# Two PSUM banks for the spread of B and two for the other products, in place of one and three

**Profile.** How to read it: one execution, slowest core, us unless ns; L and a number is a source line. 1 busy time by engine, 2 the same in 40 slices (tenths; PEclk the granted TensorE clock), 3 DMA queues, 4 the chain that set the end, 5 groups by cost and what they waited for, 6 DMA issues and landing times. The chain is left out here.

```text
span 328.6 us, 4162 instructions
## 1 busy us (share of the span) xinstructions
PE 290.6 (88%) x852; PEld 137.8 (42%) x853; DVE 287.0 (87%) x473; ACT 236.0 (72%) x644; POOL 243.2 (74%) x174
## 2 busy tenths in 40 slices
PE   2993599998999899979999989997999997986992
PEld 2841444343335344434443533454443533452552
DVE  2536999999999999999999999999999999554584
ACT  2419689999989989759868989574897672703550
POOL 4030299999999999849999999984999985692000
PEclk9998589999999999979999999999999999997999
DMA  7500402322223113211213412331113220001001
GB/s 194 163 0 9 155 33 56 105 65 68 61 65 103 66 64 94 75 60 45 83 37 92 122 59 62 84 96 34 33 64 92 71 96 0 2 2 32 0 0 37
DMA packets 14857, 21.18 MB, mean 64 GB/s; under 512 B 1639, under 2 KB 6123, under 8 KB 14830
## 3 DMA queue, kind: packets, MB, share of 16 engines
q1 hardware_dynamic: 14830, 20.90, 21.5%
HBM read 19.71 MB, written 1.18 MB: 64 GB/s over the span
## 5 line engine op out<-in xcount | busy, mean ns | idle before, releaser
L541 POOL TENSOR_TENSOR prod<-hs,C_sb 128x1024 f32<-128x1024 f32 (+1 forms) x64 | 147.7, 2324 | 31.9 <-DVE hs L913 31.7
L913 DVE TENSOR_TENSOR_SCAN hs<-dA,Dps 128x512 f32<-128x512 f32 x128 | 148.4, 1199 | 0.0
L1167 PE MATMUL Yps<-prod,ident 128*128 128x512 f32 x256 | 121.0, 602 | 0.7 <-POOL prod L541 0.2
L655 ACT ACTIVATE dA<-delta,A 128x511 f32<-128x511 f32 x128 | 84.3, 719 | 9.4 <-DVE hs L913 4.6
L879 DVE TENSOR_TENSOR Dps<-dx,Bps 128x512 f32<-128x512 f32 x128 | 80.9, 676 | 0.6 <-PE Bps L1178 0.5
L1167 PEld LDWEIGHTS Yps<-prod,ident 128*128 128x128 f32 x256 | 48.1, 192 | 56.0 <-issue 46.4
L1178 PE MATMUL Bps<-bc,selB 96*128 96x512 bf16 x64 | 25.1, 392 | 18.4 <-DVE Dps L879 10.5
L839 ACT ACTIVATE ew<-G,w 128x128 f32<-128x128 f32 x104 | 28.2, 406 | 12.2 <-issue 10.8
L1294 PE MATMUL G<-M,h2T 128*128 128x512 f32 x64 | 32.6, 623 | 1.6 <-issue 0.9
L1232 PE MATMUL G<-hT,Wc 128*128 128x512 f32 (+3 forms) x64 | 28.6, 592 | 0.0
L1329 PE MATMUL G<-W,h2T 128*128 128x512 f32 x52 | 26.6, 591 | 0.0
(11 more groups left out here) (167 smaller groups left out, 397.6 us busy)
## 6 DMA issues: line engine op xcount, KB each, us to landing
C_sb<-rows_dram SPq DMA_DIRECT2D x64, 256.0 KB, 3.1
x_sb<-in_x SPq DMA_DIRECT2D x4, 256.0 KB, 5.3
out<-x_sb SPq DMA_DIRECT2D x3, 256.0 KB, 2.3
W<-in_W SPq DMA_DIRECT2D x1, 576.0 KB, 6.4
wm<-in_wmod SPq DMA_DIRECT2D x1, 384.0 KB, 3.5
Win<-in_W_in SPq DMA_DIRECT2D x1, 256.0 KB, 4.3
ew<-in_VgT SPq DMA_DIRECT2D x1, 256.0 KB, 5.8
out<-x_sb SPq DMA_DIRECT2D x2, 128.0 KB, 2.5
```

What stands on the lines that cost most here:

```text
L541: pool.tensor_tensor(prod[:, s % NPB, 0:halves], hs[:, s % NHB, 0:halves], C_sb[:, s % NC].unsqueeze(1).to_broadcast([P, halves, T]), ALU. ...
L655: act.activation(dA[:, s % ND, h, 1:T], delta[:, q % 2, h, 1:T], ACT.Exp, scale=A[:, h, n:n + 1]).then_inc(dA_half if h == 0 else dA_ready, 1)
L913: vec.tensor_tensor_scan(hs[:, s % NHB, h], dA[:, s % ND, h], Dps[:, h], 0.0, ALU.mult, ALU.add).then_inc(scan_done, 1)
L1167: mm = pe.matmul(Yps[:, h], ident[:, :], prod[:, s % NPB, h], start=False, stop=(n == NS - 1))
```

**Old kernel.**

- median of 3 runs: 331.85 us (330.28 to 332.84)
- profiled execution, its own time: 330.5 us, span 328.6 us
- DVE (VectorE) busy: 287.0 us, 87%
- PE (TensorE) busy: 290.6 us, 88%
- POOL (GpSimd) busy: 243.2 us, 74%
- ACT (ScalarE) busy: 236.0 us, 72%

**Computes.**

```python
h = _layernorm(x) * (1 + ca) + sa
x = x + ga * mamba(h)
h = _layernorm(x) * (1 + cb) + sb
x = x + gb * ffn(h)

# mamba
x_main, z = split(h @ W_in)
x_conv = silu(causal_depthwise_conv(x_main))
delta_raw, B_in, C_in = split(x_conv @ W_x)
delta = softplus(delta_raw * dt_w + dt_b)
dA  = exp(delta[..., None] * A)                 # A = -exp(A_log)
dBx = (delta * x_conv)[..., None] * B_in[:, :, None, :]
h_t = dA_t * h_{t-1} + dBx_t                    # scan over the 512 tokens
y_t = einsum('bdn,bn->bd', h_t, C_t)            # sum over the 16 states
y = (y + D * x_conv) * silu(z) @ W_out

# ffn
w = gate(x)     # residual norms of 8 subspaces, softmax, threshold, top 2
out = x @ Wp.T + bp + einsum('te,teo->to', w, einsum('ti,eoi->teo', x, We) + be)
```

**Modification.**

`NBK`, the number of banks that the spread of B takes by turns, goes from 1 to 2, and `NG`, the number of banks of all other products, from 3 to 2. In the tail the expert product `pe_c21` of the last batch is written to the second bank of `Bps` in place of a bank of `G`. The tables of places are new throughout: most pieces, all sums and all spreads stand elsewhere. HEAD and TAIL, which are plain lists, stay. The arithmetic is the same. The diff, without most of the tables' lines:

```diff
@@ FRONT @@
-        "vec_ln1": -2.42, "act_rstd1": -2.31, "vec_shift1": 0.86, "norm1": 1.30, "pe_xT": 1.31, "act_hT": 1.89,
-        "pe_x0": 2.42, "pe_x1": 2.90, "act_x0": 3.40, "act_x1": 3.41, "pe_ssm": 4.67, "act_rows": 5.99, "pe_raw": 6.58,
...
-        "sp_rows": 9.56, "soft_sum0": 9.64, "act_soft1": 9.69, "soft_correct1": 9.70, "soft_add0": 9.79,
-        "soft_sum1": 9.80, "soft_add1": 10.08, "act_z0": 10.56, "act_z1": 10.57, "act_mid": 11.25, "vec_low": 11.26,
...
+        "vec_ln1": -2.99, "act_rstd1": -1.86, "vec_shift1": -1.22, "norm1": -1.21, "pe_xT": 1.96, "act_hT": 1.97,
+        "pe_x0": 2.31, "pe_x1": 2.40, "act_x0": 3.70, "act_x1": 3.71, "pe_ssm": 5.29, "act_rows": 5.49, "sp_rows": 6.12,
...
+        "act_mid": 9.46, "delta_x0": 9.70, "soft_add1": 9.71, "delta_x1": 10.03, "act_z0": 10.08, "vec_low": 10.90,
+        "pe_z1": 10.99, "act_z1": 13.98
...
-        "pe_x0": -5.64, "pe_x1": -4.97, "act_x0": -3.75, "act_x1": -3.24, "pe_ssm": -1.91, "act_rows": -1.35,
...
-        "act_soft1": 0.65, "soft_correct1": 0.66, "pe_z0": 0.90, "pe_z1": 1.23, "act_z0": 1.24, "act_z1": 1.25,
...
+        "pe_x0": -6.37, "act_x0": -5.31, "pe_x1": -3.87, "act_x1": -2.01, "pe_ssm": -2.00, "act_rows": -1.55,
...
+        "act_soft1": 1.07, "pe_z0": 1.55, "act_z0": 1.56, "soft_correct0": 1.67, "soft_correct1": 1.80, "vec_low": 2.37,
+        "soft_sum0": 3.84, "soft_add0": 3.85, "delta_x0": 4.42, "pe_z1": 4.59, "act_z1": 5.53, "soft_sum1": 6.72,
...
@@ BACK, its last batch @@
-        "act_sqrt": 11.37, "act_base": 11.59, "vec_gate1": 12.12, "act_gexp": 12.31, "pe_c00": 12.74,
-        "vec_ranka": 12.87, "count_ties": 12.88, "vec_rankb": 13.39, "vec_gate2": 13.40, "pe_c01": 14.12,
-        "act_c00": 14.20, "act_c01": 14.31, "pe_c10": 14.73, "pe_c11": 14.87, "pe_c20": 15.07, "pe_c21": 15.08,
-        "pe_c30": 15.09, "pe_c31": 15.10, "act_c10": 15.13, "sum0": 15.36, "act_c11": 15.44, "sum1": 15.45,
-        "act_c20": 15.47, "act_c21": 15.48, "act_c30": 15.49, "sum2": 15.51, "act_c31": 15.52, "sum3": 15.53,
...
+        "act_sqrt": 10.36, "act_base": 10.37, "vec_ranka": 11.67, "count_ties": 11.80, "vec_gate1": 12.10,
+        "act_gexp": 12.11, "pe_c00": 12.14, "vec_rankb": 12.56, "vec_gate2": 12.57, "pe_c01": 12.58, "act_c00": 12.81,
+        "act_c01": 12.91, "pe_c10": 13.64, "pe_c11": 13.65, "pe_c20": 13.71, "act_c10": 14.17, "act_c11": 14.18,
+        "act_c20": 14.36, "pe_c21": 14.80, "act_c21": 14.81, "sum0": 15.14, "sum1": 15.15, "sum2": 15.29,
+        "pe_c30": 15.50, "pe_c31": 15.51, "act_c30": 15.52, "act_c31": 15.53, "sum3": 15.54, "sum_s": 15.55,
...
 SETUP = {
-    "pe_V0": 0.03, "pe_V1": 0.04, "vec_V": 0.05, "pe_z0": 0.81, "split_b0": 0.87, "split_b1": 0.88,
-    "split_b2": 0.89, "pe_z1": 1.36, "act_z0": 1.39, "act_z1": 1.96, "split_b3": 5.95
+    "pe_V0": 0.02, "split_b0": 0.54, "split_b1": 0.69, "pe_V1": 0.79, "vec_V": 0.80, "split_b2": 1.38,
+    "pe_z0": 2.22, "act_z0": 2.23, "pe_z1": 3.46, "act_z1": 3.81, "split_b3": 5.32
 }
@@ SUM (steps from a scan to its sum; mean 2.1 before, 2.5 after) and SPREAD (mean 0.4 both) @@
-    1.29, 2.55, 1.92, 2.79, 2.85, 1.91, 1.67, 1.82, 3.13, 2.21, 2.93, 3.16, 2.80, 2.93, 1.99, 1.72,
...
+    1.66, 2.90, 1.96, 3.56, 2.62, 2.79, 2.56, 2.52, 2.53, 1.59, 3.57, 3.08, 3.18, 2.45, 3.14, 2.42,
...
@@ banks @@
-NG = 3
+NG = 2
...
-        ND, NHB, NPB, NBK, NC = 4, 4, 4, 1, 5
+        ND, NHB, NPB, NBK, NC = 4, 4, 4, 2, 5
...
-                    if q != NB - 1 or (j, i) in ((2, 1), (3, 0)):
+                    if q != NB - 1 or (j, i) == (3, 0):
                         shared_banks[(f"pe_c{j}{i}", q)] = (ew_ready, scaled(q, j, i))
...
-            return (Yps[:, i], Dps[:, i], Bps[:, 0], Yps[:, 0])[j]
+            return (Yps[:, i], Dps[:, i], Bps[:, i], Yps[:, 0])[j]
```

More of the change, by code:

```diff
@@ L58 @@
     {
[6 rows of a table removed]
-    }, {
-        "vec_ln1": -13.49, "act_rstd1": -13.48, "vec_shift1": -12.59, "norm1": -10.05, "pe_xT": -8.99, "act_hT": -8.36,
-        "pe_x0": -5.64, "pe_x1": -4.97, "act_x0": -3.75, "act_x1": -3.24, "pe_ssm": -1.91, "act_rows": -1.35,
-        "pe_raw": -1.32, "act_raw": -0.67, "sp_rows": -0.29, "act_soft0": -0.05, "soft_correct0": -0.04,
-        "act_soft1": 0.65, "soft_correct1": 0.66, "pe_z0": 0.90, "pe_z1": 1.23, "act_z0": 1.24, "act_z1": 1.25,
-        "vec_rest": 1.37, "soft_sum0": 2.42, "soft_add0": 3.68, "delta_x0": 3.69, "soft_sum1": 4.62, "soft_add1": 4.63,
-        "act_mid": 4.86, "vec_low": 7.54, "delta_x1": 7.60
-    }, {
[L73 to L78, removed]
[6 rows of a table added]
+    }, {
+        "vec_ln1": -13.09, "act_rstd1": -12.10, "vec_shift1": -12.09, "norm1": -11.85, "pe_xT": -7.16, "act_hT": -7.15,
+        "pe_x0": -6.37, "act_x0": -5.31, "pe_x1": -3.87, "act_x1": -2.01, "pe_ssm": -2.00, "act_rows": -1.55,
+        "pe_raw": -1.54, "sp_rows": -1.17, "vec_rest": -0.53, "act_raw": 0.15, "act_soft0": 0.25, "act_mid": 1.05,
+        "act_soft1": 1.07, "pe_z0": 1.55, "act_z0": 1.56, "soft_correct0": 1.67, "soft_correct1": 1.80, "vec_low": 2.37,
+        "soft_sum0": 3.84, "soft_add0": 3.85, "delta_x0": 4.42, "pe_z1": 4.59, "act_z1": 5.53, "soft_sum1": 6.72,
+        "soft_add1": 6.73, "delta_x1": 6.74
+    }, {
+        "vec_ln1": -2.73, "act_rstd1": -2.54, "vec_shift1": -2.53, "norm1": -0.69, "pe_xT": 2.18, "act_hT": 2.19,
+        "pe_x0": 7.42, "pe_x1": 8.47, "act_x0": 8.48, "act_x1": 8.49, "pe_ssm": 9.26, "act_rows": 9.56,
+        "sp_rows": 10.39, "vec_rest": 10.55, "act_mid": 10.56, "pe_raw": 10.78, "act_raw": 10.79, "act_soft0": 10.80,
+        "act_soft1": 10.81, "vec_low": 11.25, "pe_z0": 12.38, "pe_z1": 12.39, "act_z0": 12.40, "act_z1": 12.41,
+        "soft_correct0": 12.77, "soft_sum0": 12.78, "soft_correct1": 12.79, "soft_add0": 12.80, "soft_sum1": 12.81,
+        "soft_add1": 12.82, "delta_x0": 12.83, "delta_x1": 12.99
@@ L84 @@
     {
[5 rows of a table removed]
-        "act_gexp": 11.17, "vec_rankb": 11.25, "act_base": 11.38, "vec_gate2": 11.59, "act_c00": 12.14,
[3 rows of a table removed]
-        "sum_b": 19.07, "sum_g": 19.42, "sum_x": 19.94, "sp_out": 20.74
-    }, {
[4 rows of a table removed]
-        "sq_rb3": 13.50, "act_sqrt": 13.81, "pe_base": 15.11, "vec_ranka": 15.20, "count_ties": 15.21,
[4 rows of a table removed]
-        "sum3": 19.88, "sum_s": 20.71, "sum_b": 24.16, "sum_g": 25.28, "sum_x": 25.29, "sp_out": 25.58
-    }, {
[4 rows of a table removed]
-        "act_sqrt": 11.37, "act_base": 11.59, "vec_gate1": 12.12, "act_gexp": 12.31, "pe_c00": 12.74,
-        "vec_ranka": 12.87, "count_ties": 12.88, "vec_rankb": 13.39, "vec_gate2": 13.40, "pe_c01": 14.12,
[3 rows of a table removed]
-        "sum_s": 15.54, "sum_b": 15.55, "sum_g": 15.56, "sum_x": 15.57, "sp_out": 15.58
[4 rows of a table added]
+        "pe_base": 12.10, "act_base": 12.34, "vec_ranka": 12.85, "count_ties": 12.92, "vec_gate1": 13.03,
[4 rows of a table added]
+        "sum_b": 20.33, "sum_g": 20.61, "sum_x": 24.48, "sp_out": 25.20
+    }, {
[4 rows of a table added]
+        "vec_ranka": 8.26, "vec_gate1": 8.36, "act_gexp": 8.37, "count_ties": 8.52, "pe_c00": 9.15, "vec_rankb": 9.71,
[4 rows of a table added]
+        "sum_x": 26.85, "sp_out": 28.36
+    }, {
[4 rows of a table added]
+        "act_sqrt": 10.36, "act_base": 10.37, "vec_ranka": 11.67, "count_ties": 11.80, "vec_gate1": 12.10,
[4 rows of a table added]
+        "sum_b": 15.56, "sum_g": 15.57, "sum_x": 15.58, "sp_out": 15.59
     }
```

**Predicted.** The prediction took the vector engine as the limit: 331.85 - 0.7 (idle regained) + 0.4 (two-bank waits, head and tail) - 1.3 (earlier last sums) + 0.6 (table loads) gives about 330.9, rounded to 330.8 us, range 326.5 to 335.5.

**Effect.** The kernel now needs 3.4% more time.

The changed kernel takes 343.11 us (341.77 to 343.84), the kernel before 331.82 us in the same comparison: a ratio of 1.0336, 95% interval 1.0303 to 1.037. It is 11.3 us slower. The profiled execution took 341.77 us, its span 339.9 us (before 330.5 and 328.6).

What follows compares the result with a forecast made beforehand.

Steps and rivals of the forecast that it cites:

- VectorE is the limit in the steps, and its scans and products stay as they are: Steps, 50 to 200 us: vector engine busy 49.69 to 50.00 of each 50 us; two 1195 ns scans and two 678 ns products stay.
- The spread's second bank and better places give 0.7 us of VectorE idle back: From 40 to 284 us: spread ready early and other work placed better return some 0.7 of about 1.7 us vector idle.
- Table loads and a fuller ScalarE cost 0.6 us: Silu pieces in separate steps in four places: some 10 us of table loads on the scalar engine, 0.6 us of vector idle.
- The last batch but one moves a step earlier and saves 1.3 us in the tail: Gate and expert products about one step earlier; first of the last two sums runs under the last scan: 1.8 us, 1.3 counted.
- Two banks in rotation cost 0.2 us in the tail, as TensorE sets the pace there: Tail: the two-bank order of the other products costs little, 0.2 us, as TensorE, not the bank, set the pace.
- The strongest way to slower: late sums and bank waits in TensorE's fixed order, some 0.1 us in each of 60 steps, about 336 us: Steps: with the fuller scalar engine, scans wait some 0.1 us in each of 60, about 336 us; slower by over 1%: 0.21.

**Why the prediction was wrong.**

The prediction was 330.8 us, 326.5 to 335.5; the kernel took 343.11 us, 11.3 us more than before. The main cause is the new places, more than the banks. With two banks for the spread and three for the other products the old places took 330.01 us and the new ones 339.33 us, 9.3 us apart. (Both kernels sum the two halves of the channels in one bank, which leaves their separation out, and put one expert product of the tail elsewhere; their instructions are as many and as large.) The changed kernel, with two banks for the other products, took 343.11 us, another 3.8 us; in the traces this lies in the tail (49.30 us against 46.22), as the steps took 254.6 and 255.2 us. From the kernel before to the old places with two and three banks it was 1.9 us the other way (331.89 to 330.01 us): -1.9 + 9.3 + 3.8 = 11.2 us. The shares depend on the path: in the old order with 26 pieces moved, which cost 5.8 us by itself, going from one and three banks to two and two cost 12.5 us.

Most of the loss lies in steps 40 to 50. TensorE was busy 44.1 us in place of 37.5 there, and its blocks stood ahead of spreads and sums in its queue. These ten steps took 48.0 us in place of 41.5, as VectorE was idle 3.8 us more and its small operations of the gate were stretched by 3.4 us more, each held up until an operation of GpSimd ended.

Point by point:

- *VectorE is the limit in the steps, and its scans and products stay as they are.* Right for the durations (1198 and 678 ns after). But an engine that is 99 to 100% busy before can lose time to anything that is late, and can hardly gain.
- *The spread's second bank and better places give 0.7 us of VectorE idle back.* This is the step that failed. The bank's part was fair: with the old places VectorE's only wait for a spread fell from 0.55 to 0.29 us and the whole to 330.01 us. (The idle time from which the 0.7 us were to come was put at 1.7 us; its six terms add up to 1.5.) The places' part was assumed, not read: apart from ScalarE's table loads and the end of the last batch but one, no moved piece was priced. In the changed kernel the 64 steps took 254.6 us against 244.1, 6.05 us more of VectorE idle and 3.65 us more of stretched small operations.
- *Table loads and a fuller ScalarE cost 0.6 us.* Eight more loads (10 us) were counted; four came (5.1 us), and no scan waited for dA. The engine that filled up was TensorE: busy 44.1 us in steps 40 to 50 in place of 37.5, after less than before in steps 24 to 40 (55.3 for 60.6 us). With the third shared bank back these ten steps took 49.6 us, though TensorE's waits for a shared bank between 36 and 300 us had fallen from 5.6 to 0.4 us, so it took no missing bank to make them long. With the pieces of steps 28 to 52 at their old places they took 40.9 us, but steps 24 to 40 then lost 10 us (342.83 us in all).
- *The last batch but one moves a step earlier and saves 1.3 us in the tail.* Half right: in the changed kernel the last two sums began 0.7 us sooner. With two and three banks they began 1.7 us sooner, and the tail was 46.22 us with the new places and 47.52 us with the old.
- *Two banks in rotation cost 0.2 us in the tail, as TensorE sets the pace there.* Too small: the residual norms, the same list of pieces, took 12.6 us with two shared banks and 11.0 us before, 1.7 us more, with the lower clock for 3.4 us in both. TensorE waits 0.94 us in them for VectorE to be done with a bank, and its later blocks start later for it. The whole tail was 49.30 us with two shared banks and 46.22 us with three, but in the latter the last sums also came sooner and one expert product stands elsewhere.
- *The strongest way to slower: late sums and bank waits in TensorE's fixed order, some 0.1 us in each of 60 steps, about 336 us.* The right mechanism, at about half its size and with the wrong shape. The loss isn't a little in each step: most steps of the changed kernel take the 3.42 us that they took before. Eight places hold 6.6 us of VectorE's idle time, before it was one of 0.55 us. In the longest, 2.31 us, a wait of TensorE for a bank, its fallen clock and the blocks ahead of a spread add up. On top come GpSimd operations that met VectorE's gate, one of them because a sum was late.

Not settled: how the 9.3 us of the places divide among single moves. With ten pieces of the changed kernel put elsewhere, the stretched operations of steps 40 to 50 fell from 5.1 to 0.4 us, but VectorE's idle there rose from 4.1 to 7.9 us and the whole stayed at 342.08 us.

**What to carry to other kernels.**

When a change comes with new tables of places, read the new order as a change of its own: add up the work of the in-order engine in each stretch of steps and compare it with what the limiting engine needs there. An order and a set of buffers can be fitted to each other. Here the new order with the old banks took 355.1 us, and the old order, with the 26 moves that two shared banks made necessary, 350.5 us with the new banks; both are worse than 343.1 and 331.8. To tell order and buffers apart one needs a run in which the order is unchanged and only the buffers grow. If the limiting engine is full, look for what the change can make late, rather than for what it can save.

**What the runs showed of the hardware that was not expected.**

- A VectorE operation of 4 columns took 2.11 us in place of 0.16 when a GpSimd product (2.34 us) had started 0.25 us earlier; comparisons of 256 columns took 1.5 to 2.5 us in place of 0.43. The trace books this as VectorE busy time: 3.65 us of the 5.4 us by which it grew are such stretches in the steps.
- After waits of 2.32 and 4.66 us TensorE's next blocks ran at the lower clock level (sums of 2.83 and 3.62 us against 1.88). Up to the spread behind them this cost some 1.8 and 3.1 us more than the wait itself (an estimate from the same blocks at the full clock). Other waits had no such effect: after 3.19 us a sum took 1.88 us, after 2.54 us 1.98 us.
- More run-ahead can hurt: with every spread a step earlier the kernel took 360.9 us, and a second spread bank added 4.0 us in the old order with 26 pieces moved (346.4 to 350.5 us).
